# Graph layer: the means of many batches in two products, ten buffers of masked maxima, and the clip inside the last pair's maxima

## The diff under test

- `colsum` holds the column sums of all batches, and the means come from two products: batches 0 and 1 in slot 1 behind the fifth pair, batches 2 to 15 at the head of the last slot. The stationary operand has 2 or 14 columns. Their split into high and low parts (`split_sums`) and their copy out and store are made twice in place of 16 times.
- The ring of masked maxima has ten buffers. It runs on from batch to batch.
- `front_rows` on VectorE moves from before the last pair's maxima into their middle (behind the first four of eight), and on ScalarE from before the copy of the fifth pair's result to before that of the last one.
- The bank rotation has an entry `gap` ahead of the turned rows in place of the mean's.

```diff
+PROBS = 10
+MEANS = ((0, 2), (2, NBATCH))
...
-        colsum = sb("colsum", [P, KT])
-        cs_hi, cs_lo = sb("cs_hi", [P, KT, P], F32R), sb("cs_lo", [P, KT, P], F32R)
+        colsum = sb("colsum", [P, KT, NBATCH])
+        cs_hi, cs_lo = sb("cs_hi", [P, KT, NBATCH], F32R), sb("cs_lo", [P, KT, NBATCH], F32R)
...
-        prob = sb("prob", [P, 8, N])
+        prob = sb("prob", [P, PROBS, N])
...
             + [(("rows", 0), (clip_done, 1), (qbrow_done, 2))]
+
+            + [(("gap", 0), (adjT_done, 3))]
             + [(("qbT", 0), (qb_done, 1))]
             + [(("z", t), (gate_done, t + 1)) for t in range(NT)]
-            + [(("hm", 0), (hm_done, 1))]
...
+        def prob_slot(b, n):
+            return (b.index * GH * NT + n) % PROBS
...
-            front_before = [[(front_norm,)], [], [(front_h, 3), (front_colsum,)], [], [(front_rows,)], []]
+            front_before = [[(front_norm,)], [], [(front_h, 3)], [], [], [(front_rows,)]]
...
-            def mean(f):
-
-                pe.wait_ge(cshi_done.sem, cshi_done.done(f, 1))
-                pe.wait_ge(cslo_done.sem, cslo_done.done(f, 1))
-                wait_bank(pe, f, "hm")
-                split_product(bank("hm")[:, 0:D], [(cs_hi[:, k], cs_lo[:, k], w_hi[:, k], w_lo[:, k])
-                                                   for k in range(KT)]).then_inc(hm_ready.sem, 1)
+            def mean(i):
+
+                rows = MEANS[i][1] - MEANS[i][0]
+                pe.wait_ge(cshi_done, i + 1)
+                pe.wait_ge(cslo_done, i + 1)
...
+                split_product(bank("gap")[0:rows, 0:D],
+                              [(cs_hi[:, k, 0:rows], cs_lo[:, k, 0:rows], w_hi[:, k], w_lo[:, k])
+                               for k in range(KT)]).then_inc(hm_ready, 1)
...
-                if att is not None:
-                    mean(att)
+                if att is not None and att.index == LAST:
+                    mean(1)
...
+                    if att is not None and (att.index, pr) == (1, 4):
+                        mean(0)
...
-                        dve.wait_ge(prob_used.sem, prob_used.done(b, n - 7))
-                        dve.scalar_tensor_tensor(out=prob[:, n % 8], in0=g_all[:, g_slot(b, pr) + a],
+                        dve.wait_ge(prob_used.sem, prob_used.done(b, n - PROBS + 1))
+                        dve.scalar_tensor_tensor(out=prob[:, prob_slot(b, n)], in0=g_all[:, g_slot(b, pr) + a],
...
             front = [[[front_norm], [], [front_shift], []], [[], [], [front_transposed], []], [[], [], [], []],
-                     [[], [], [], [front_colsum]], [[], [], [front_rows], []], [[], [], [], []]]
+                     [[], [], [], [front_lone]], [[], [], [], []], [[], [front_rows], [], []]]
```

More of the change, by code:

```diff
@@ L461, in __init__ @@
         self.gate_out = Steps(sem("gate_out"), 16)
-        self.hmean_out = Steps(sem("hmean_out"), 16)
+        self.hmean_out = sem("hmean_out")
         self.out_ready = steps("out_ready", PAIRS)
@@ L502, in graph_phase @@
         hb_rows = sb("hb_rows", [P, D], F32R)
-        hb32 = sb("hb32", [P, D])
         adjT = [sb(f"adjT{i}", [P, NT, N], BF16) for i in range(2)]
@@ L517, in graph_phase @@
         g_all = sb("g_all", [P, 2 * G_RING, N])
-        prob = sb("prob", [P, 8, N])
+        prob = sb("prob", [P, PROBS, N])
         flat_prob = prob[:, :, :].rearrange("p a n -> p (a n)")
         stage = flat_prob[:, 0:2 * KT * D].rearrange("p (i k n) -> p i k n", i=2, k=KT)
+        hb32 = flat_prob[:, 2 * KT * D:(2 * KT + 1) * D]
         oT = [sb(f"oT{i}", [P, N]) for i in range(2)]
@@ L556, in graph_phase @@
         lone_done = steps("lone_done", 1)
-        cshi_done = steps("cshi_done", 1)
-        cslo_done = steps("cslo_done", 1)
+        cshi_done, cslo_done = sem("cshi_done"), sem("cslo_done")
         h_ready = steps("h_ready", NT)
@@ L563, in graph_phase @@
         gate_done = steps("gate_done", NT)
-        hm_ready = steps("hm_ready", 1)
-        hm_done = steps("hm_done", 1)
+        hm_ready, hm_done = sem("hm_ready"), sem("hm_done")
         thT_ready = steps("thT_ready", KT)
@@ L609, in gate_bank @@
         def gate_bank(batch, t):
-            return ps_o[1] if (batch.index, t) == (0, 1) else bank("z", t)
+            if batch.index == 0 and t < 2:
+                return (bank("gap"), ps_o[1])[t]
+            return bank("z", t)
         G_AHEAD = 2
+        def prob_slot(b, n):
+            return (b.index * GH * NT + n) % PROBS
         def g_slot(b, pr):
@@ L621, in _ @@
                     sp.sem_inc(s, t.credit)
-            for s in (gate_out, hmean_out, g_out, *g_in, le.raw_in, le.gate_in, le.h0_in, le.x_in, le.hmean_in,
+            for s in (gate_out, g_out, *g_in, le.raw_in, le.gate_in, le.h0_in, le.x_in, le.hmean_in,
                       le.x1_out, le.adj_in, *le.twice_in):
@@ L663, in store_gate, with store_mean @@
                 sp.dma_start(parts["gate"][batch.index, :, :, :], gate[:, :, :]).then_inc(gate_out.sem, 16)
-                sp.wait_ge(hm_done.sem, hm_done.done(batch, 1))
+            def store_mean(i):
+                first, last = MEANS[i]
+                sp.wait_ge(hm_done, i + 1)
                 sp.sem_inc(alone_sp, 1)
-                sp.dma_start(parts["hmean"][batch.index, :, :], hmean[0:1, :]).then_inc(hmean_out.sem, 16)
+                sp.dma_start(parts["hmean"][first:last, 0, :], hmean[0:last - first, :]).then_inc(hmean_out, 16)
             def store_raw(batch):
@@ L692, in stored_parts @@
                     sp.sem_inc(alone_sp, 1)
-                for s in (gate_out, hmean_out):
-                    sp.wait_ge(s.sem, s.done(b, 16))
-                    sp.sem_inc(alone_sp, 1)
+                sp.wait_ge(gate_out.sem, gate_out.done(b, 16))
+                sp.sem_inc(alone_sp, 1)
+                sp.wait_ge(hmean_out, 16 if b.index < MEANS[0][1] else 32)
+                sp.sem_inc(alone_sp, 1)
             def load_weights(n, w):
@@ L710, in load_weights_vf @@
             def load_weights_vf():
-                sp.wait_ge(hm_done.sem, hm_done.done(Batch(0, NBATCH - 1), 1))
+                sp.wait_ge(hm_done, 2)
                 sp.sem_inc(alone_sp, 1)
@@ L744, in slot @@
                         spread_g(front, pr)
+                if at in (1, LAST):
+                    store_mean(0 if at == 1 else 1)
                 if at in (2, 9):
@@ L799, in slot @@
                 if at == LAST:
-                    pool.wait_ge(hm_ready.sem, hm_ready.done(att, 1))
+                    pool.wait_ge(hm_ready, 2)
                     clear_rest(pool, le)
@@ L810, in load_consts @@
                               ).then_inc(le.consts_in, 16)
-            for s in (adj_cast, h0_done, hi_done, adjT_done, cshi_done, th_done, hs_done, gate_done,
-                      hm_done, thT_done, qbrow_done, grow_done, qb_done, oT_done, raw_done):
+            for s in (adj_cast, h0_done, hi_done, adjT_done, th_done, hs_done, gate_done,
+                      thT_done, qbrow_done, grow_done, qb_done, oT_done, raw_done):
                 act.sem_inc(s.sem, s.credit)
@@ L849, in front_transposed @@
                 act.wait_ge(lo_done.sem, lo_done.done(f, 0))
-                act.wait_ge(cslo_done.sem, cslo_done.done(f, 0))
-                act.wait_ge(cshi_done.sem, cshi_done.done(f, 0))
                 for k in range(KT):
@@ L854, in front_transposed, with split_sums @@
                     act.activation(hT_hi[:, k], bank("hT", k)[:, :], ACT.Identity,
[L855 to L862, removed]
+                                   accum_out=colsum[:, k, f.index:f.index + 1]).then_inc(hi_done.sem, 1)
+            def split_sums(i):
+                first, last = MEANS[i]
+                act.wait_ge(hi_done.sem, hi_done.done(Batch(0, last - 1), KT))
+                if i > 0:
+                    act.wait_ge(hm_ready, i)
+                act.activation(cs_hi[:, :, 0:last - first], colsum[:, :, first:last], ACT.Identity, scale=1.0 / N
+                               ).then_inc(cshi_done, 1)
             def front_h(f, *tiles):
@@ L883, in gates @@
                                    ).then_inc(gate_done.sem, 1)
-            def mean(f):
-                act.wait_ge(hmean_out.sem, hmean_out.done(f, 0))
-                act.wait_ge(hm_ready.sem, hm_ready.done(f, 1))
-                act.activation(hmean[:, :], bank("hm")[:, 0:D], ACT.Copy).then_inc(hm_done.sem, 1)
+            def mean(i):
+                rows = MEANS[i][1] - MEANS[i][0]
+                if i > 0:
+                    act.wait_ge(hmean_out, 16 * i)
+                act.wait_ge(hm_ready, i + 1)
+                act.activation(hmean[0:rows, :], bank("gap")[0:rows, 0:D], ACT.Copy).then_inc(hm_done, 1)
             def front_adjT(f):
@@ L932, in lead @@
             def lead(at, pr):
+                if (at, pr) in ((0, 5), (LAST - 1, 5)):
+                    split_sums(0 if at == 0 else 1)
                 if at in (3, 10) and pr == 0:
@@ L960, in slot @@
                         turned(tail, PAIRS - 1)
```

(43 more changed lines are left out.)

## The program it belongs to

```python
h  = relu(layernorm(x))                          # feat_in
hh = einsum('bnd,ade->bane', h, W)               # 12 heads of 32
th = tanh(hh)
attn = th @ w_src + swapaxes(th @ w_dst, 2, 3)   # then leaky relu, slope 0.2
attn = where(adj, attn, -999.0); attn = softmax(attn)
out  = elu(einsum('banm,bame->bane', attn, hh) + b)
gate = sigmoid(h @ H_w.T + H_b)
x    = x + gate * out + (1 - gate) * h
# then attention of 6 heads under the same adj, a second layer
```

## The kernel as it stood

| what | value |
|---|---|
| time, median of 3 runs | 1858.51 us (1857.59 to 1858.52) |
| profiled execution, its own time | 1860.71 us |
| its span | 1858.4 us, mean clock of TensorE 0.993 |
| TensorE busy | 1764.9 us (95%) |
| VectorE busy | 1492.8 us (80%) |
| ScalarE busy | 1096.8 us (59%) |
| transfers of the row to all partitions (`g_g_all`) | 96, 512 KB each, 6.0 us from issue to landing |

### Its profile

How to read it: one execution, slowest core, us unless ns; L and a number is a source line. 1 busy time by engine, 2 the same in 40 slices (tenths; PEclk the granted TensorE clock), 3 DMA queues, 4 the chain that set the end, 5 groups by cost and what they waited for, 6 DMA issues and landing times.

```text
span 1858.4 us, 30278 instructions
## 1 busy us (share of the span) xinstructions
PE 1764.9 (95%) x9360; PEld 1173.4 (63%) x9360; DVE 1492.8 (80%) x2973; ACT 1096.8 (59%) x2488; POOL 558.7 (30%) x622
## 2 busy tenths in 40 slices
PE   5999999999999999977999999999999999999999
PEld 4455555555555555535676777777777676777776
DVE  3888899999899998876777777787777777777765
ACT  4454545554454554526757666776677667667664
POOL 0000011111111111006535643563455355535210
PEclk9999999999999999988999999999999999999999
DMA  4333544334353343423432452345234424442221
GB/s 118 135 141 122 189 143 143 143 143 160 134 197 119 124 152 126 146 94 117 136 106 73 154 160 77 99 153 160 60 121 153 139 65 137 153 131 65 89 75 57
DMA packets 112323, 232.82 MB, mean 125 GB/s; under 512 B 13138, under 2 KB 75108, under 8 KB 112164
## 3 DMA queue, kind: packets, MB, share of 16 engines
q1 hardware_dynamic: 93444, 205.31, 32.4%
q10 hardware_dynamic: 18720, 25.58, 5.5%
HBM read 154.32 MB, written 63.95 MB: 117 GB/s over the span
## 4 chain that ended last, share of the span: by engine, by line
PE 78%; ACT 7%; issue 6%; DVE 5%; DMA 2%; ACTq 1%; POOL 1%; SPq 0%; DVEq 0%; POOLq 0%
PE g_ps_o L1118 18%; PE a_ps_f L1693 15%; PE g_ps_f L999 9%; PE a_ps_p L1747 9%; PE a_ps_o L1760 8%; PE a_ps_s L1736 4%; PE a_ps_s L1737 4%; DVE g_prob L1253 3%; PE a_ps_m L1693 3%; PE g_ps_t L1089 3%; PE g_ps_f L1068 2%; ACT a_half L397 1%; ACT a_guest L300 1%; PE g_ps_f L1007 1%; ACT g_thT L876 1%
## 5 line engine op out<-in xcount | busy, mean ns | idle before, releaser
L1253 DVE SCALAR_TENSOR_TENSOR g_prob<-g_g_all,g_qb,g_adjT 128x512 f32<-128x512 f32 x768 | 539.2, 771 | 59.8 <-PE g_ps_o L1118 57.7
L1630 ACT ACTIVATE a_prob<-a_prob,a_neg_max 128x512 f32<-128x512 f32 x384 | 274.4, 717 | 203.1 <-DVE a_neg_max L1851 201.9
L1118 PE MATMUL g_ps_o<-g_prob,g_h 128*33 128x512 f32 x1536 | 378.9, 602 | 8.7 <-DVE g_prob L1253 8.7
L1851 DVE CUSTOM_DVE_ANT_0 a_prob<-a_ps_s,a_mask 128x512 f32<-128x512 f32 x384 | 249.1, 685 | 72.4 <-PE a_ps_s L1737 70.5
L1747 PEld LDWEIGHTS a_ps_p<-a_ident,a_prob 128*128 128x128 f32 x1536 | 170.9, 141 | 110.5 <-issue 47.7
L1118 PEld LDWEIGHTS g_ps_o<-g_prob,g_h 128*33 128x33 f32 x1536 | 88.5, 111 | 239.9 <-issue 155.6
L1747 PE MATMUL a_ps_p<-a_ident,a_prob 128*128 128x128 f32 x1536 | 208.4, 277 | 12.1 <-ACT a_probT L1636 10.5
L1859 DVE COPY a_probT<-a_ps_p 128x512 f32<-128x512 f32 x192 | 132.0, 688 | 102.2 <-PE a_ps_p L1747 100.7
L1760 PE MATMUL a_ps_o<-a_probT,a_v 128*64 128x512 f32 x768 | 187.5, 609 | 25.4 <-issue 25.0
L776 POOL TENSOR_TENSOR g_rstd<-g_mv,a_minus_half 128x4 f32<-128x4 f32 x16 | 19.2, 1203 | 619.4 <-DVE g_mv L1173 610.3
L1736 PE MATMUL a_ps_s<-a_half,a_half 128*128 128x512 f32 x384 | 156.9, 409 | 7.2 <-DVE a_neg_max L1851 4.1
(11 more groups left out here) (196 smaller groups left out, 3885.5 us busy)
## 6 DMA issues: line engine op xcount, KB each, us to landing
g_g_all<-g_rows_scratch SPq DMA_DIRECT2D x96, 512.0 KB, 6.0
raw_scratch<-g_raw SPq DMA_DIRECT2D x16, 794.0 KB, 3.5
a_raw<-raw_scratch SPq DMA_DIRECT2D x16, 794.0 KB, 6.0
g_xin<-x SPq DMA_DIRECT2D x16, 768.0 KB, 6.3
h_scratch<-g_h SPq DMA_DIRECT2D x16, 768.0 KB, 3.2
gate_scratch<-g_gate SPq DMA_DIRECT2D x16, 768.0 KB, 5.7
a_gate<-gate_scratch SPq DMA_DIRECT2D x16, 768.0 KB, 8.0
a_h<-h_scratch SPq DMA_DIRECT2D x16, 768.0 KB, 9.4
```

Of the source, the lines that this page charges most:

```text
L1118: pe.matmul(ps_o[pr % 2][64 * a:64 * a + GE + 1, :], h2[att.parity][:, m, h], prob[:, n % 8], start=m == 0, stop=m == NT - 1).then_inc(pro ...
L1253: dve.scalar_tensor_tensor(out=prob[:, n % 8], in0=g_all[:, g_slot(b, pr) + a], scalar=qb[p][:, m, h:h + 1], in1=adjT[p][:, m], op0=ALU.ma ...
L1630: act.activation(tile, tile, ACT.Exp, bias=neg_max[:, h, t:t + 1], scale=-1.0, accum_out=den[:, h, t:t + 1]).then_inc(exp_done.sem, 1)
L1851: dve.tensor_tensor_reduce(out=prob[:, prob_slot(b, g, t, a)], in0=ps_s[a][:, :], in1=mask[b.parity][:, t], scale=-1.0 / AE ** 0.5, scalar ...
```

## Measured

Run time stayed within half a per cent, down by 0.35%.

| what | before | after |
|---|---|---|
| time, median | 1857.86 us (6 runs, 1854.6 to 1858.52) | 1850.08 us (6 runs, 1848.92 to 1852.29) |
| ratio | | 0.9965, 95% interval 0.9953 to 0.9977 |
| profiled execution, its own time | 1860.71 us | 1852.17 us |
| its span, mean clock of TensorE | 1858.4 us, 0.993 | 1850.4 us, 0.993 |
| TensorE busy | 1764.9 us | 1750.5 us |

The kernel is 7.8 us faster, which is clear of the noise, and 27 us short of the forecast of 1823 us.

The account below looks back on a forecast made before the run. TensorE was taken to set the pace in the graph phase. 24.8 us from the mean's product plus about 20 from the last pairs, less 9 taken back, gave 36 us less: 1823 us, 1812 to 1838 in 8 of 10 cases.

Parts of the forecast that it names:

- the product of the mean: On TensorE's own chain: 1.77 us per product, 14 of 16 removed, so 24.8 us come off whole.
- the last pairs: Last pair's passes in each slot: two more buffers' lead covers nearly all of 1.39 us lost, about 20 us in 15 slots.
- 0.6 us per slot for VectorE: Head of the slot: TensorE comes 1.77 us sooner, VectorE doesn't, so about 0.6 us per slot, 9 us, is taken back.
- a maximum at 0.67 us: VectorE's masked maxima: two more buffers let it run ahead by two maxima, 1.34 us at 0.67 each.
- arrives at the last pair: VectorE's 1.34 us lead from two more buffers reaches the last pair and covers nearly all of its 1.39 us loss.
- The way to a slower kernel: Later clip's row reaches VectorE late at each slot's head, costing over 3 us per slot, about 1868 us; slower 0.03.

## Afterwards

### Why the prediction was wrong

The kernel became 7.8 us faster, 1850.08 us against 1857.86, where 35 were forecast (1823 us, 1812 to 1838). The direction was right, and so was TensorE as the engine that sets the pace in most of the slot; two terms of the sum were three to four times too large. For the product of the mean the forecast counted 24.8 us less 9 that it took back, 15.8, and the heads of slots 1 to 14 (on TensorE, from the transposes of the row terms to the second pair's passes) gave 3.6. For the last pairs it counted 20 us, and they gave 5.9.

**The main cause of both: where TensorE was to become faster, VectorE was not ready any sooner.** TensorE's time was saved and then spent again, in waits for VectorE.

**The product of the mean had filled such a wait.** The forecast said that the product stands on TensorE's own chain "so it comes off whole", and took back 0.6 us per slot for VectorE. This second number is the mis-sized term: it was 1.5 us. TensorE shows busy there, but the first pair's passes behind the product need the head's maxima, and the transposes of the next batch need the norm, the norm needs the shift, and the shift stands in VectorE's order behind the scaling of h and eight maxima. In eight of slots 1 to 14 that chain ended at the same time as TensorE's with the product in it, or later, and nothing came off: in slot 11 TensorE takes 16.05 us for the head with the product and 16.04 without. Only one slot gave the product's whole 1.57 us, and four gave 0.3 to 0.8. The means moved alone, with eight buffers and the clip in its old place, gave no difference that can be measured (1856.07 us against 1857.2). Nine matmuls of the same shape put back into the changed kernel at each of these heads, 24.8 us of work, cost 3.4 us by the medians.

**Why VectorE was late there: GpSimd.** The forecast took a maximum at 0.67 us. At the head of a slot the element-wise end of the first layer for the first two batches runs on GpSimd, and eight maxima beside it take 6.4 to 8.4 us in place of 5.38. The trace of the kernel before had such rows in twelve of its sixteen slots, one of them beside the rows that the forecast used, and the sum left them out:

```profile
485.67 7.41 DVE L1253 SCALAR_TENSOR_TENSOR g_prob<-g_g_all,g_qb,g_adjT 128x512 f32<-128x512 f32 x8
```

With that work of GpSimd cut to 8 of 384 columns, the changed kernel takes 1830.16 us and the one before 1852.19, and the change is worth 22 us: the heads then give 18.5 us in place of 3.6.

**The last pair.** Two buffers more were to cover nearly all of the 1.39 us that its passes lose, about 20 us. They gave 0.35 us per slot. Of the 5.9 us over slots 1 to 14, 1.4 are slot 1's alone, where the moved product gives VectorE the time with eight buffers too. By the medians the ring of ten and the clip's new place are worth 6 us together (1856.07 to 1850.08); no run has one without the other. The step that failed is that the lead "arrives at the last pair". VectorE had it, and spent it: with two of the last pair's maxima done the ring was full, it waited 1.33 us for TensorE, made two more, and only then did the clip of 2.6 us. The last four maxima came behind both. With the clip behind the first two maxima, in place of that wait, the last pair's passes took 3.69 us in place of 4.67 and the kernel 1836.96 us. So with ten buffers the passes no longer lose anything to speak of; the clip's place in the middle was one step too late. Whether eight buffers would do with the clip there was not tried.

**The way to a slower kernel did not come about.** The clip is later, but the row that it makes arrived in time: VectorE waited for those transfers 2.7 us in the whole run, at 6.5 us from issue to landing.

Small costs were not foreseen. At the head of slot 1 VectorE waits 3.15 us for ScalarE's split of the first two batches' sums, which makes that head 15.06 us in place of 14.52. The first product of means adds 1.57 us between the last two pairs of slot 1. At the end of slot 14 the row terms come later from ScalarE, which has a norm of the first batches' layer ahead of them, and TensorE loses 0.5 us (1.5 us with the clip behind the first two maxima).

The shift moved four maxima earlier gave 5.6 us, not the 17 that the transposes had waited: the transposes then ran without a wait, and TensorE waited for the second pair's maxima and for the low parts of the next batch's turned h instead. What a lighter VectorE at the head would give with the clip in its best place was not tried.

### What to carry to other kernels

Before work is taken off the busiest engine, follow the next thing that this engine will need from another, and measure both chains from their last common point; the shorter gap between them is all that the removal can give. Here the two ended within 0 to 2 us, and a count of busy time didn't show it. And where a ring of buffers is made deeper, look at where in the follower's order the next full-ring wait falls. In this kernel the other work belonged exactly there, and two maxima behind that place the gain of ring and clip was 6 us in place of 19.

### What the runs showed of the hardware

VectorE's maxima (two tensors read from SBUF, 128x512 fp32) slow down where GpSimd works on tensors of its own: eight took 8.39 us beside five GpSimd operations of 384 columns (slot 11), and 5.38 us beside as many of 8 columns or beside none. The Trainium skill, "SBUF — State Buffer", section "Who interferes with whom", says that a VectorE instruction with two SBUF inputs contends with a GpSimd instruction that reads SBUF; the trace agrees. The Trainium skill, same page, section "Terms", says that the port pair which the two share is held for the full instruction and that the loser fully blocks. The five operations take 6.2 us together in the profile, whose spans for GpSimd are rough, and the maxima lost 3.0 us, so the maxima did not stand still for the whole of those spans. What part of a span blocks them no run here shows.

The nine matmuls of the mean cost 1.77 us from start to start where TensorE does not wait, but only 1.57 us come off a head without any wait (14.52 to 12.95 us in slot 2): the transposes ahead of the first pair's passes take 0.53 us in place of 0.35 when the passes follow them directly.
